# A decoder layer on one core: all head pairs in blocks of two, turned inside the scores' banks, and similarities as three fp32r products

## The chip, the cores and the metric

The kernel runs on one core of a Trainium2 chip. The metric is device microseconds of one execution, as the median of the runs. Before the change it is 157.99 us over 3 runs (157.64, 157.99 and 158.17).

The engines go by these names: PE is TensorE (its weight loads are PEld), DVE VectorE, ACT ScalarE, POOL GpSimd, and SP issues most DMAs. PE writes only to PSUM, which here is eight banks of 128 partitions x 512 fp32 values.

## The reference

Three sublayers, each on a layer norm of x (shape 2 x 256 x 128) and added to x:

```
x = x + attn(layernorm(x))        # 16 heads of 64; softmax(q k^T / 8) v, then w_o
x = x + xattn(layernorm(x), ctx)  # ctx: 2 x 512 x 128
x = x + ffn(layernorm(x))         # 8 experts of 512 hidden, top 2 by a router
# xattn:
sim  = sigmoid(beta + alpha * C X^T)            # 512 x 256 for each batch
mask = one_hot(argmax over the 512 contexts)
out_k = ((sim * mask) X + C) / (sum of mask + 1)
out  = X + sim^T out_k
```

All data are fp32. The argmax decides which context row a token is added to, so the similarities enter it with their full precision.

## The kernel before, in words

**The attention.** A *step* `s` is a pair of heads of one batch: 8 pairs x 2 batches = 16 steps. A *unit* `u` is one head of a step, so there are 32. For each step PE projects queries and keys (`project`, L658, into one PSUM bank, copied to `qk` by DVE in `copy_qk`, L1031) and makes the scores of both units (`scores`, L677). For each unit DVE takes the row maxima (`row_max`, L1042), ACT the exponentials with their sums (`exponentials`, L490), DVE the reciprocals (`reciprocal`, L1047), POOL multiplies (`normalise`, L338), PE transposes the four 128 x 128 quarters (`turn`, L692), ACT copies them out of PSUM (`copy_turned`, L499) and PE multiplies them with the values (`attend`, L702). DVE copies the result to `oT` (`copy_two`, L1055, for two steps; `copy_o`, L1051, for one), and `project_out` (L718) multiplies it with `w_o`.

**The banks.** While five blocks run, scores of unit u stand in one of four banks, later in one of three (`score_bank`, L158). Every unit is turned into the same bank, `bank_turned = bank[3]` (L137), so `turn(u)` waits until `turn(u - 1)` has been copied (L694). Bank 4 is a score bank in the blocks and later serves the cross attention together with `bank_m`.

**The order of the work.** Each engine has one program, written out by hand; an instruction that waits on a semaphore holds all that stand behind it on its engine. The first ten steps go as five *blocks* k of two steps (`WIDE = 5`; PE at L894, ACT at L552, POOL at L415, DVE at L1237). In a block PE does both steps' scores, then the attention products of the two steps before, and then turns the block's four units with a projection, a piece of the values (`project_v`, L637) or of the output projection between one turn and the next. ACT starts copying turned units between the third and the fourth unit's exponentials. The last six steps go singly (L925), with the attention products two steps and the turns one step behind the scores; batch 0's cross attention is threaded into steps 10 to 15.

**The cross attention.** The context is transposed in `turn_context` (L735) and copied to `ctxT` (L1163). After batch 0's output projection (`residual`, L1059, and the layer norm), `turn_tiles(2)` transposes the tokens, `copy_x2nT` (L506) copies them, `similarity` (L750) makes one fp32 product of 128 x 512 for each tile of 128 tokens, DVE copies it to `sims` (L1073), and two paths leave it. `sim_exponential` (ACT), `offset_exponential` (POOL), `largest` and `choose` (DVE) find the argmax, `weight_token` (DVE) and `one_hot` (POOL) prepare `aggregate` (PE). `similarity_turned` (PE), `simT_tanh` (ACT) and `sigmoid` (POOL) make the weights for `cross_out` (PE, L784). DVE's `context_rows` and `cross_residual` stand between and behind.

**The experts.** For batch 0 and then for batch 1, PE makes hidden layers as three fp32r products of split operands (`hidden`, L816) and output layers (`expert_out`, L864; `expert_out_split`, L838). Batch 1's output projection ends in the first of these, and its cross attention is threaded through them. POOL splits W1 in the blocks (`split_hi`, `split_lo`, L323 and L327) and W2 in `split_second` (L366): two matrices in block 4, one in step 10, and three behind batch 1's masks. SP reloads a W1 buffer once it is split (L281), and all W2 loads stand behind those in its queue.

## Time and profile before

| | |
|---|---|
| median of 3 runs | 157.99 us |
| the profiled execution | 157.87 us |
| its span, first to last instruction | 155.9 us |
| PE busy | 149.8 us (96%) |
| DVE, ACT, POOL busy | 96.8, 87.6, 87.4 us (62, 56, 56%) |
| DMA | 8.36 MB, 54 GB/s |

The span runs from the first to the last instruction of the profiled execution; 2 us of the execution lie around it. The busy time of PE counts matmuls with modelled ends, so it also covers pauses in the matmul stream. "xN" in a row is the number of instructions in it; an fp32 matmul is two of them (two passes), a transposition or an fp32r product is one. The names behind a line number are the tiles that are written and read.

### The profile page before, as it was taken

The page shows a single profiled execution, that of the slowest core. Times are in us where ns is not written, and L with a number is a line of the kernel's source. Part 1 is how long each engine was busy: PE and PEld are TensorE (multiplying, and loading weights), DVE is VectorE, ACT ScalarE, POOL GpSimd, SP SyncE. Part 2 cuts the span into 40 slices and gives each one's busy share as a digit, 9 for nine tenths or more (in the row PEclk, how much of TensorE's full clock was granted, in tenths as well). Part 3 has the DMA queues.
Part 4 walks back from the last instruction along what each step waited for, and adds up shares of the span by engine and source line. Part 5 has one row for each costly group of instructions (what it writes and reads, how often), then busy time and mean ns, then how long its engine had stood idle before and what let it go on. Part 6 is the DMA issues. An engine that isn't in the chain of part 4 may idle for free.

```text
span 155.9 us, 3258 instructions
## 1 busy us (share of the span) xinstructions
PE 149.8 (96%) x1105; PEld 122.1 (78%) x1105; DVE 96.8 (62%) x265; ACT 87.6 (56%) x247; POOL 87.4 (56%) x141
## 2 busy tenths in 40 slices
PE   6998999999999999999999999999999999999993
PEld 6673667667567796566678878969999999999993
DVE  0577577584857528879885553746645666656913
ACT  3119577493855816498835828469662355446540
POOL 1435959779695982978835500103798105636740
DMA  4999240289100000000000000000000000250001
GB/s 115 234 261 355 51 139 0 67 231 341 43 0 0 4 0 0 0 0 4 2 0 0 4 0 2 4 0 0 0 4 0 0 0 4 60 177 2 4 0 34
DMA packets 15951, 8.36 MB, mean 54 GB/s; under 512 B 7312, under 2 KB 14656, under 8 KB 15936
## 3 DMA queue, kind: packets, MB, share of 16 engines
q1 hardware_dynamic: 15664, 8.04, 19.5%
q8 instruction: 9, 0.15, 0.4%
q10 hardware_dynamic: 272, 0.13, 0.3%
q14 instruction: 6, 0.05, 0.1%
HBM read 7.89 MB, written 0.27 MB: 52 GB/s over the span
## 4 chain that ended last, share of the span: by engine, by line
PE 83%; DVE 7%; ACT 3%; POOL 2%; DMA 2%; issue 1%; ACTq 0%; POOLq 0%
PE bank L881 12%; PE bank L698 10%; PE bank L673 8%; PE bank L714 7%; PE bank L687 7%; PE bank L833 5%; PE bank L834 5%; PE bank L835 5%; PE bank L730 5%; DVE nmax L1044 4%; PE bank L655 3%; PE bank L756 2%; PE bank L779 2%; PE bank L789 2%; PE bank L852 2%; PE bank L854 2%
## 5 line engine op out<-in xcount | busy, mean ns | idle before, releaser
L341 POOL TENSOR_SCALAR probs<-probs,rden 128x256 f32<-128x256 f32 x64 | 29.9, 484 | 19.9 <-DVE rden L1049 19.8
L495 ACT ACTIVATE probs<-bank,nmax 128x256 f32<-128x256 f32 x64 | 29.6, 477 | 13.9 <-DVE nmax L1044 13.9
L545 ACT ACTIVATE hid<-bank,b1s 128x256 f32<-128x256 f32 x64 | 25.2, 477 | 17.0 <-PE bank L835 17.0
L503 ACT ACTIVATE probsT<-bank 128x512 f32<-128x512 f32 x32 | 19.1, 598 | 18.5 <-PE bank L698 18.3
L1044 DVE TENSOR_REDUCE nmax<-bank 128x2 f32<-128x512 f32 x32 | 20.4, 680 | 5.4 <-PE bank L687 5.3
L698 PEld LDWEIGHTS bank<-ident,probs 128*128 128x128 f32 x128 | 14.0, 141 | 11.6 <-issue 5.8
L698 PE MATMUL bank<-ident,probs 128*128 128x128 f32 x128 | 20.0, 279 | 1.6 <-POOL probs L341 1.3
L881 PE MATMUL bank<-w,hid 128*128 128x128 f32 x160 | 19.6, 275 | 0.0
L833 PE MATMUL bank<-xThi,w1hi 128*128 128x256 f32 x64 | 19.2, 299 | 0.0
L881 PEld LDWEIGHTS bank<-w,hid 128*128 128x128 f32 x160 | 18.7, 192 | 0.5 <-issue 0.5
L834 PE MATMUL bank<-xTlo,w1hi 128*128 128x256 f32 x64 | 17.9, 279 | 0.0
L835 PE MATMUL bank<-xThi,w1lo 128*128 128x256 f32 x64 | 17.8, 279 | 0.0
L687 PE MATMUL bank<-qk 64*128 64x256 f32 x128 | 16.8, 394 | 0.0
L714 PE MATMUL bank<-probsT,v 128*64 128x256 f32 x128 | 16.5, 389 | 0.3 <-ACT probsT L503 0.3
L384 POOL CAST hid_hi<-hid 128x512 fp32r<-128x512 f32 x12 | 9.6, 802 | 12.3 <-ACT hid L545 11.7
L1035 DVE COPY qk<-bank 128x512 f32<-128x512 f32 x16 | 11.0, 690 | 8.7 <-PE bank L673 8.7
L673 PE MATMUL bank<-xaT,wqkv 128*128 128x256 f32 x64 | 16.4, 381 | 0.0
L335 POOL TENSOR_TENSOR rstd<-vare,half 128x2 f32<-128x2 f32 x6 | 4.3, 714 | 17.3 <-DVE vare L1021 17.3
L687 PEld LDWEIGHTS bank<-qk 64*128 64x128 f32 x128 | 11.4, 186 | 3.0 <-issue 1.7
L495 ACT ACTIVATION_READ_ACCUMULATOR probs<-bank,nmax 128x1 f32 x64 | 13.3, 208 | 0.0
L714 PEld LDWEIGHTS bank<-probsT,v 128*64 128x64 f32 x128 | 8.1, 136 | 6.6 <-issue 2.0
L1185 DVE TENSOR_TENSOR hid_lo<-hid,hid_hi 128x512 fp32r<-128x512 f32 x12 | 10.0, 848 | 4.3 <-POOL hid_hi L384 4.3
(118 smaller groups left out, 277.2 us busy)
## 6 DMA issues: line engine op xcount, KB each, us to landing
w1raw<-L_ffn_W SPq DMA_DIRECT2D x8, 256.0 KB, 3.9
w<-L_ffn_W SPq DMA_DIRECT2D x8, 256.0 KB, 4.5
wqkv<-L_attn_w_qkv SPq DMA_DIRECT2D x4, 256.0 KB, 4.7
wqkv<-L_attn_w_qkv SPq DMA_DIRECT2D x4, 128.0 KB, 3.6
ctx_sb<-ctx SPq DMA_DIRECT2D x1, 512.0 KB, 4.9
wo<-L_attn_w_o SPq DMA_DIRECT2D x1, 512.0 KB, 5.8
probsT<-rows SPq DMA_DIRECT2D x1, 384.0 KB, 4.5
probsT<-rows SPq DMA_DIRECT2D x1, 256.0 KB, 4.0
```

Source lines behind the costliest of these rows:

```text
L341: last = nc.gpsimd.tensor_scalar(probs[:, u % NP, t], probs[:, u % NP, t], rden[:, u, t:t + 1], 1.0, ALU.mult, ALU.mult)
L495: last = nc.scalar.activation(probs[:, u % NP, t], score_bank(u)[:, t * S:(t + 1) * S], ACT.Exp, bias=nmax[:, u, t:t + 1], accum_out=den[: ...
L545: last = nc.scalar.activation(hid[:, p % NHID, i], bank_hidden[p % 4][:, i * S:(i + 1) * S], ACT.Gelu, bias=b1s[:, c:c + 1])
L673: last = nc.tensor.matmul(proj_bank(s)[:, a * S:(a + 1) * S], wqkv[:, a, j * P:(j + 1) * P], xaT[:, b * S:(b + 1) * S], start=True, stop=True)
L687: last = nc.tensor.matmul(score_bank(u)[:, t * S:(t + 1) * S], qk[r, s % NQK, t * P:(t + 1) * P], qk[r, s % NQK, S:2 * S], start=True, sto ...
L698: last = nc.tensor.transpose(bank_turned[:, c * S + t * P:c * S + (t + 1) * P], probs[:, u % NP, t, c * P:(c + 1) * P], ident[:, :])
L714: last = nc.tensor.matmul(bank_o[hh * N:(hh + 1) * N, attended(s)], v[:, b * QT + c, h * N:(h + 1) * N], probsT[:, (2 * s + hh) % NPT, c], ...
L833: nc.tensor.matmul(dst, w1hi[:, e, cols], xThi[:, tok], start=True, stop=False)
L834: nc.tensor.matmul(dst, w1hi[:, e, cols], xTlo[:, tok], start=False, stop=False)
L835: last = nc.tensor.matmul(dst, w1lo[:, e, cols], xThi[:, tok], start=False, stop=True)
L881: last = nc.tensor.matmul(expert_bank(n, g)[:, g * P:(g + 1) * P], hid[:, (2 * n + c // 2) % NHID, c % 2, g * P:(g + 1) * P], w2[:, e, c], ...
L1044: nc.vector.tensor_reduce(nmax[:, u], score_bank(u).rearrange("p (t s) -> p t s", s=S), AX_X, ALU.max, negate=True).then_inc(max_ready, 1)
```

## The change

All 16 steps go in blocks of two, so there are eight blocks. Scores of a unit stand in one of five banks (units 0 to 19) or four (from unit 20 on), and the unit is turned into the very bank in which its scores stood. Scores therefore wait for the copy of the turned unit that had the bank. In each block all the other work of PE comes ahead of the four turns, which stand together at its end, and ACT does all four units' exponentials before its four copies. Batch 0's cross attention goes to blocks 4 to 7, the first five output pairs of batch 1 behind them. The context and the normalised tokens of the cross attention are each kept as a rounded fp32r part and the rest, and a similarity is three fp32r products. Three of the W2 splits move ahead of batch 1's masks on POOL.

The diff, cut to its core:

```diff
-    WIDE = 5
+    TWOS = STEPS // 2
...
-        ctxT = sb("ctxT", [P, B, K])
+        ctx_hi = sb("ctx_hi", [P, B, K], F32R)
+        ctx_lo = sb("ctx_lo", [P, B, K], F32R)
...
-        def score_bank(u):
-            return (bank[0], bank[1], bank[2], bank_x)[u % 4] if u < WIDE_UNITS else bank[u % 3]
+        def unit_bank(u):
+            return bank[u % 5] if u < FIVE_BANKS else bank[u % 4]
...
             # POOL
+            for k in range(TWOS):
                 normalise(u)
                 normalise(u + 1)
                 normalise(u + 2)
+                normalise(u + 3)
                 if 2 * k < E:
                     split_hi(2 * k)
                     split_lo(2 * k)
                     split_hi(2 * k + 1)
                     split_lo(2 * k + 1)
+                if k == 4:
+                    split_second(0)
+                    root(2)
                     split_second(1)
+                if k == 5:
+                    offset_exponential(0)
+                    offset_exponential(1)
                     one_hot(0)
+                    one_hot(1)
+                if k == 6:
+                    sigmoid(0)
+                    sigmoid(1)
+                if k == 7:
                     root(3)
             root(4)
+            for m in range(2, 5):
+                split_second(m)
             offset_exponential(2)
...
             # ACT
             def copy_x2nT(b):
-                nc.scalar.activation(xnT[:, b * S:(b + 1) * S], bank_m[:, 0:S], ACT.Copy).then_inc(x2nT_ready, 1)
+                nc.scalar.activation(xThi[:, b * S:(b + 1) * S], bank_m[:, 0:S], ACT.Copy).then_inc(x2hi_ready, 1)
...
+            for k in range(TWOS):
                 exponentials(u)
                 exponentials(u + 1)
                 if k == 0:
                     copy_v(1)
+                if k == 5:
+                    copy_x2nT(0)
                 exponentials(u + 2)
+                if k == 1:
+                    copy_xaT(1)
+                exponentials(u + 3)
+                if k == 5:
+                    sim_exponential(0)
+                    sim_exponential(1)
                 copy_turned(u)
-                exponentials(u + 3)
                 copy_turned(u + 1)
                 copy_turned(u + 2)
                 copy_turned(u + 3)
+                if k == 5:
                     simT_tanh(0)
                     simT_tanh(1)
+            copy_x3nT(0)
+            router_tanh(0)
...
             # PE
             def scores(s):
-                if s > 2 * WIDE - 1:
-                    pe.wait_ge(exp_ready, 2 * s - 1)
+                if 2 * s + 1 >= FIVE_BANKS + 4:
+                    pe.wait_ge(pT_ready, 2 * s - 2)
                 elif s >= 2:
-                    pe.wait_ge(exp_ready, 2 * s - 2)
+                    pe.wait_ge(pT_ready, 2 * s - 3)
...
             def turn(u):
                 pe.wait_ge(probs_ready, u + 1)
-                if u >= 1:
-                    pe.wait_ge(pT_ready, u)
...
             def similarity(t):
-                nc.tensor.matmul(bank_cross[t % QT][:, :], xnT[:, t * P:(t + 1) * P], ctxT[:, t // QT], start=True, stop=True)\
-                    .then_inc(sim_psum, 1)
+                nc.tensor.matmul(dst, xThi[:, tok], ctx_hi[:, b], start=True, stop=False)
+                nc.tensor.matmul(dst, xThi[:, tok], ctx_lo[:, b], start=False, stop=False)
+                nc.tensor.matmul(dst, xTlo[:, tok], ctx_hi[:, b], start=False, stop=True).then_inc(sim_psum, 1)
...
+            for k in range(TWOS):
                 scores(s)
                 scores(s + 1)
                 if k == 0:
                     project_v(1)
                     project_v(2)
                 else:
                     attend(s - 2)
                     attend(s - 1)
+                if k == 1:
+                    turn_tiles(1, xn)
+                if k == 5:
+                    turn_tiles(2, xn)
+                if k < 7:
+                    project(s + 2)
+                if k < 4:
+                    project_v(k + 3)
+                if k == 4:
+                    project_out(0, 0, PAIRS)
+                if k == 5:
+                    similarity(0)
+                    similarity(1)
+                if k == 6:
+                    aggregate(0)
+                if k < 7:
+                    project(s + 3)
+                if k == 3:
+                    project_v(7)
+                if k == 7:
+                    cross_out(0)
+                turn(u)
+                turn(u + 1)
+                turn(u + 2)
+                turn(u + 3)
                 if k in (1, 2):
                     turn_context(k - 1)
                 if k == 3:
                     turn_b1()
+                if k == 5:
+                    similarity_turned(0)
                     similarity_turned(1)
+            project_out(1, 0, 3)
+            turn_tiles(3, xn)
             project_out(1, 3, 3)
+            logits(0)
             attend(STEPS - 2)
+            attend(STEPS - 1)
             hidden(0)
+            project_out(1, 6, 2)
             hidden(1)
             hidden(2)
             hidden(3)
...
             # DVE
+            def rest_x2(b):
+                dve.wait_ge(x2hi_ready, b + 1)
+                nc.vector.tensor_tensor(xTlo[:, tok], bank_m[:, 0:S], xThi[:, tok].bitcast(F32), ALU.subtract)\
+                    .then_inc(x2_split, 1)
...
             def copy_context(b):
-                nc.vector.tensor_copy(ctxT[:, b], bank_m[:, :]).then_inc(ctxT_ready, 1)
+                after(done(nc.vector.tensor_copy(ctx_hi[:, b], bank_m[:, :])))
+                nc.vector.tensor_tensor(ctx_lo[:, b], bank_m[:, :], ctx_hi[:, b].bitcast(F32), ALU.subtract)\
+                    .then_inc(ctxT_ready, 1)
...
```

DVE's program goes by blocks too. A block is now: the first three maxima, the first reciprocal, the fourth maximum, the second reciprocal, the copy of two steps' attention results, the third reciprocal, the first q/k copy, the fourth reciprocal, a piece of the values, the second q/k copy, and in blocks 1 and 2 the context. The layer norm of batch 1 is applied at the end of block 0 instead of ahead of it. In block 5 the tokens' layer norm is applied first, `rest_x2(0)` stands before the third reciprocal, the copies of the similarities before the second q/k copy, and both searches for the largest at the end; in block 6 the two `weight_token` stand before the fourth maximum and `context_rows(0)` at the end. `cross_residual(0)` and what follows from it come behind block 7.

## Rows read from the trace of the kernel before

**Rows 1.** The page: PE's busy time (part 1), the chain by engine (part 4)

```profile
PE 149.8 (96%) x1105; PEld 122.1 (78%) x1105; DVE 96.8 (62%) x265; ACT 87.6 (56%) x247; POOL 87.4 (56%) x141
...
PE 83%; DVE 7%; ACT 3%; POOL 2%; DMA 2%; issue 1%; ACTq 0%; POOLq 0%
```

**Rows 2.** The chain of waits, block 2: start us, us, engine, line, instructions

```profile
28.45 1.93 PE bank L687 x16
30.38 1.88 PE bank L714 x16
32.26 0.59 PE bank L742 x4
32.85 0.44 PE bank L698 x4
33.28 0.86 PE bank L673 x4
34.15 0.54 PE bank L698 x4
34.69 0.86 PE bank L655 x2
```

**Rows 3.** The timeline, blocks 0 and 2: start us, us, [idle time before]

```profile
9.43 2.00 PE L687 MATMUL bank<-qk 64*128 64x256 f32 x16
...
10.14 0.93 DVE L1028 TENSOR_SCALAR xn<-xr,mv,rstd 128x128 f32<-128x128 f32 x2
...
29.55 1.89 DVE L1044 TENSOR_REDUCE nmax<-bank 128x2 f32<-128x512 f32 x3 [0.90 <-PE bank L687]
...
30.27 0.47 ACT L495 ACTIVATE probs<-bank,nmax 128x256 f32<-128x256 f32 x1 [1.19 <-DVE nmax L1044]
...
31.61 1.84 POOL L341 TENSOR_SCALAR probs<-probs,rden 128x256 f32<-128x256 f32 x4 [1.29 <-DVE rden L1049]
...
33.32 0.60 ACT L503 ACTIVATE probsT<-bank 128x512 f32<-128x512 f32 x1 [0.20 <-PE bank L698]
...
34.03 0.42 PEld L698 LDWEIGHTS bank<-ident,probs 128*128 128x128 f32 x4 [0.28 <-issue]
```

**Rows 4.** The chain of waits, from block 4 to the routing weights' turn

```profile
48.39 1.87 DVE nmax L1044 x3
...
66.84 0.58 ACT probsT L503
...
78.62 1.99 PE bank L779 x16
...
82.21 1.79 PE bank L789 x16
...
98.07 0.22 PE bank L805 x2
```

**Rows 5.** The chain of waits: an fp32 similarity pair, and one fp32r product

```profile
64.24 1.91 PE bank L756 x4
...
100.43 0.12 PE bank L833
```

**Rows 6.** Groups by line: busy us, mean ns of one, idle before

```profile
L329 POOL TENSOR_TENSOR w1lo<-w1raw,w1hi 128x512 fp32r<-128x512 f32 x8 | 10.2, 1269 | 0.3
...
L1185 DVE TENSOR_TENSOR hid_lo<-hid,hid_hi 128x512 fp32r<-128x512 f32 x12 | 10.0, 848 | 4.3 <-POOL hid_hi L384 4.3
...
L363 POOL TENSOR_SCALAR mask<-iota_k,idxf 128x512 f32<-128x512 f32 x4 | 6.3, 1577 | 2.3 <-DVE idxf L1089 2.3
...
L516 ACT ACTIVATE expn<-sims,nab 128x512 f32<-128x512 f32 x4 | 3.1, 809 | 1.1 <-DVE sims L1078 1.1
...
L1165 DVE COPY ctxT<-bank 128x512 f32<-128x512 f32 x2 | 1.4, 681 | 0.0
```

**Rows 7.** Windows: busy us (instructions) of PE, PEld, DVE, ACT, POOL; clock; DMA

```profile
70.00:80.00 10.00, 9.71 (x72) 6.90 (x69) 8.58 (x24) 7.52 (x25) 8.20 (x13) 1.00 0.01 2
```

**Rows 8.** Who waited for whom: total us, times, longest

```profile
POOL expn L347 <- ACT expn L516: 6.8, 1, 6.8
```

More of the change, by code:

```diff
@@ L136, in decoder_layer @@
         bank = [stack.enter_context(nc.psum_tensor(f"bank{n}", [P, 512], F32)) for n in range(8)]
-        bank_turned = bank[3]
         bank_proj, bank_o, bank_m = bank[5:8]
@@ L150, in v_bank @@
             return bank_o if n in (1, 3) else bank_m
-        bank_first = [bank_m, bank_turned]
+        bank_first = [bank_m, bank[3]]
         def proj_bank(s):
             return bank_x if s == 1 else bank_proj
-        def score_bank(u):
-            return (bank[0], bank[1], bank[2], bank_x)[u % 4] if u < WIDE_UNITS else bank[u % 3]
-        def attended(s):
-            return slice(s % 2 * S, (s % 2 + 1) * S) if s < 2 * WIDE - 2 else slice(0, S)
+        def unit_bank(u):
+            return bank[u % 5] if u < FIVE_BANKS else bank[u % 4]
         def expert_bank(n, g):
@@ L413, in _ @@
             scale_queries(2)
-            for k in range(WIDE):
+            for k in range(TWOS):
                 u = 4 * k
-                if k == WIDE - 1:
+                if k == 4:
                     scale_and_offset()
@@ L460, in _ @@
             sigmoid(3)
-            for m in range(3, len(SPLIT)):
-                split_second(m)
+            split_second(5)
             root(5)
@@ L494, in exponentials @@
                 for t in range(QT):
-                    last = nc.scalar.activation(probs[:, u % NP, t], score_bank(u)[:, t * S:(t + 1) * S], ACT.Exp,
+                    last = nc.scalar.activation(probs[:, u % NP, t], unit_bank(u)[:, t * S:(t + 1) * S], ACT.Exp,
                                                 bias=nmax[:, u, t:t + 1], accum_out=den[:, u, t:t + 1])
@@ L551, in _ @@
             copy_v(0)
-            for k in range(WIDE):
+            for k in range(TWOS):
                 u = 4 * k
-                if k == 1:
-                    copy_xaT(1)
                 exponentials(u)
@@ L893, in _ @@
             project(1)
-            for k in range(WIDE):
+            for k in range(TWOS):
                 s, u = 2 * k, 4 * k
@@ L1232, in _ @@
             copy_qk(1)
-            layernorm_apply(1, xr, xn)
-            dve.wait_ge(const_ready, 2)
-            nc.vector.tensor_copy(xm[:, :, D:D + 2], ones[:, :].unsqueeze(1).to_broadcast([P, QT, 2])).then_inc(ones_ready, 1)
-            for k in range(WIDE):
+            for k in range(TWOS):
                 s, u = 2 * k, 4 * k
+                if k == 5:
+                    layernorm_apply(2, xr, xn)
                 row_max(u)
@@ L1242, in _ @@
                 reciprocal(u)
+                if k == 6:
+                    weight_token(0)
+                    weight_token(1)
                 row_max(u + 3)
@@ L1246, in _ @@
                     copy_v(2)
-                else:
+                elif k < 6:
                     copy_two(s - 2)
+                if k in (0, 6):
+                    copy_qk(s + 2)
+                if k >= 6:
+                    copy_two(s - 2)
+                if k == 5:
+                    rest_x2(0)
+                reciprocal(u + 2)
+                if 0 < k < 6:
+                    copy_qk(s + 2)
+                reciprocal(u + 3)
+                if k < 4:
+                    copy_v(k + 3)
+                if k == 4:
+                    residual(0)
+                if k == 5:
+                    copy_similarity(0)
+                    copy_similarity(1)
+                if k < 7:
+                    copy_qk(s + 3)
+                if k == 0:
+                    layernorm_apply(1, xr, xn)
+                    dve.wait_ge(const_ready, 2)
+                    nc.vector.tensor_copy(xm[:, :, D:D + 2],
+                                          ones[:, :].unsqueeze(1).to_broadcast([P, QT, 2])).then_inc(ones_ready, 1)
                 if k in (1, 2):
```

201 lines of the change are left out of this document (35 added, 166 removed).

## The prediction

> **What bounds the kernel now.** I read the page first: TensorE (PE) is busy 96% of the span, and 83% of the chain that ended last is PE [rows 1]. Busy time hides waits here, so I went to the chain in order of time. From 98.07 us on it stays on PE until the last few us [rows 4]: the experts' part can only be shortened by giving PE less to do. Before that, in the attention, the chain leaves PE again and again, and what a wait costs is read from the length of the same piece with and without it. Four transpositions of a unit ("a turn") take 0.44 us straight behind other transpositions, but 0.54 behind a projection [rows 2]. The timeline says why: every turn writes the one bank `bank[3]`, so it waits for ScalarE (ACT) to copy the turn before it. That copy runs from 33.32 to 33.92, the next turn's load starts at 34.03 [rows 3]. A second kind of wait is the softmax itself. In block 2 the scores start at 28.45; the maxima (VectorE, DVE) follow at 29.55, the exponentials at 30.27, the normalisations (GpSimd, POOL) at 31.61 [rows 2, 3]. In blocks 2 and 1 PE has enough else to do; in block 4 the chain leaves PE for DVE at 48.39 [rows 4]. From 66.84, where batch 0's cross attention meets the single steps, ACT, DVE and POOL hold the chain for most of 8 us [rows 4]; PE still shows 9.71 of 10 us busy there, at a granted clock of 1.00, the upper of its two levels (2.4 GHz) [rows 7].
>
> **The change, part by part.** I lay out PE's new order from prices in the rows, then ask of each block which wait ends after PE's other work.
>
> *PE's prices* [rows 2, 4]: scores of two steps 1.93, their attention products 1.88, a projection 0.86, a value piece 0.86, a turn 0.44 (four times in a row now: 1.76), context transpositions 0.44 behind turns (0.59 behind attention products, and I keep those 0.15 for whatever follows the products now), aggregate 1.99, cross output 1.79; 16 passes of 128 columns cost 1.79, so a pair of the output projection 0.45. The 0.44 needs no wait between turns: each now has its own bank, and the one thing it waits for is the normalised unit. The Trainium skill ("TensorE: Matmul & The Clock Gate", Part 4: PE-mode transpose) puts a 128x128 transposition at about 275 ns within a kernel; by that a block's 16 would cost an estimated 4.4 us instead of 1.76. Four in 0.44 contradict it here, and the row is used.
>
> *Sum of work* from the first scores (9.43) to the routing weights' turn (98.07 before): block 0: 1.93 + three value pieces 2.58 + two projections 1.72 + 1.76 = 8.0. Block 1, with two token transpositions (0.22, half a turn), one context: 9.0. Block 2: 8.7. Block 3 (two value pieces, the small bias turn 0.2): 9.4. Block 4 (eight output pairs, 3.6): 11.0. Block 5 (tokens 0.22, two similarities 1.4, eight transpositions of them 0.88): 9.9. Block 6: 9.4. Block 7: 7.5. Then eight output pairs, tokens, logits (0.5), two attention products and four hidden groups of six products at 0.12 [rows 5]: 9.1. Together 82.0, against 98.07 - 9.43 = 88.6 now [rows 3, 4]. The difference, 6.6 us, is waits that are removed, and 0.5 of similarities; new waits come off it.
>
> *New waits.* Relative to a block's start S, rows 2 and 3 give: maxima from S + 1.1, exponentials from S + 1.8, 0.92 a unit, normalised units at 4.1, 5.0, 5.9 and 6.9 (POOL 0.92 each). PE's filler ends near S + 6.4, so the turns end at 8.2 and never wait in a plain block. Scores now wait for the copy of the turned unit instead of its exponentials; behind them in PE's queue stands everything. The copies (0.60 each) start at S + 6.95; the first is done at 7.55, the third at 8.75, and the next block's two score groups want them at about 8.2 and 9.2: no wait, 0.4 us to spare.
> - Block 0: the normalisation of batch 1 (0.93 [rows 3]) leaves the front of DVE's queue, so maxima start half a us sooner; a value piece waits 0.1 for ACT.
> - Block 1: batch 1's tokens are copied behind three units' exponentials: 0.2 for the value piece.
> - Blocks 2 and 3: the context copy on DVE becomes a copy (0.68) [rows 6] and a subtraction. The nearest row for the latter is 0.85 (same shape, from SBUF); from below the copy's 0.68. I take 0.85, it being a subtraction to fp32r. These 1.6 us start with the block, so the first maximum comes at 1.65 instead of 1.1. The second projection waits for a q/k copy that is queued behind the third reciprocal: 0.45 and 0.5.
> - Block 4: none; it loses the 0.5 that it has.
> - Block 5: DVE's subtraction of the token halves (0.42, half of that 0.85) waits for ACT, and behind it stand a reciprocal and a q/k copy: 0.25.
> - Block 6: block 5's two similarity exponentials on ACT (0.81 each) [rows 6] stand before its turned copies, which end 1.3 us into block 6; the second scores wait 0.2 and the first 0.2. DVE ends the search for the largest at about S + 2.4, so the exponentials start at 3.1; the masks on POOL (1.58 each) [rows 6] end at 4.05, still in time for the first normalisation at 4.55. The last unit is normalised at 9.6, its turn wants it at 9.5. In all 0.7.
> - Block 7 and the end: 0.35, from the last copies and DVE's context rows, which end as the first maximum is wanted.
>
> Together 2.5. POOL's moved work costs nothing: the splits of W1 (two subtractions of 1.27 [rows 6] and two roundings of half that, 3.8 us a block) end 1.9 into the next block, 1.3 before a normalisation is due; if that cover went, every us beyond it would come to the turns after another 2.2. SP's later W1 and W2 loads wait for these splits, which end no later than now in blocks 0 and 1. Three W2 splits (of the same size, 5.7) move behind the fifth inverse root, into the 6.8 us in which POOL waits for the second batch's exponentials [rows 8]; without that cover they would hold its masks, and the aggregate behind them.
>
> *Similarities.* Two now take 1.91 on PE [rows 5], 0.95 each. Three fp32r products of 512 columns are not in the trace: from 256 columns at 0.12 [rows 5] 0.7; if 512 columns ran at fp32's pass (half of a 0.86 value piece [rows 2]) 1.3. The product's kind is that of the 0.12 row, so 0.7: 0.25 saved four times, two of them (0.5) behind 98.07. The ends move the sum by +2.4 us at most. The second batch's subtraction on DVE (0.42) lies beside PE's hidden group and bias products.
>
> *Sum*: 6.6 - 2.5 = 4.1, and 0.5 behind: 4.6 off the profiled execution's 157.87 us, 153.3; the runs' median stands 0.12 above that execution, so **153.4 us**. A measurement can tell 0.3% (0.5 us) from no change.
>
> **Rivals.**
> 1. *The queues bind more.* In blocks 1 to 3 DVE has four maxima (2.5), four copies at 0.69 (2.8), reciprocals (0.6) and a context (1.6), 7.5 of 8.8 us, so late maxima may cost 0.5 to 0.6 more in each of six blocks: 153.4 + 3.3 = 156.7. For it: the 0.4 us of slack above. Against: block 2's own timeline keeps its terms. Chance 0.16. In the other direction, waits that overlap (1.6 of the 2.5 gone) give 151.8: 0.08.
> 2. *The change gives back what it takes*, because PE's busy 96% is the true work and the 0.54s return as waits of turns for the normalisation: 158.0. Against it is the 0.44 with no wait. Chance 0.07.
> 3. *Slower: batch 0's cross attention in blocks 5 and 6.* With whole blocks there is less else to run there: if the two exponentials and two tanhs on ACT (four at 0.8 [rows 6], 3.2) and the search on DVE (four passes at 0.68 with their small steps, an estimated 3.6) all stand bare between score groups, 6.8 replaces my 0.95: 159.2. It decides from 4.6 us beyond my forecast on. For it: 66.84 ff. is where PE waits today, and any delay of the similarity copies passes undiminished to block 6's scores. Against: most of it falls under 5 us of PE work in the rest of block 5. Chance 0.10.
> 4. *Slower: the clock falls.* Turns now go round five, then four banks, with PE pausing before each. If the granted clock fell to 1.2 GHz for block 6, its 9.4 us of work would double: 162.8. The Trainium skill ("TensorE: Matmul & The Clock Gate", A second HAM failure mode: psum-queue depth-cycling) has such a fall where banks are cycled with short pauses. The trace does not agree so far: 1.00 through today's waits [rows 7]. Chance 0.03.
>
> **How the numbers follow.** Forecast as summed, 152.2 to 155.5: 0.56. Faster takes it, both halves of rival 1: 0.80; same 0.07; slower 0.13. The range reaches from all but 0.7 of the waits gone (151.6) to the edge of no change (157.5), which takes in the 2.4 us of the similarities' upper end and leaves rivals 3 and 4 out.
>
> **What would show it.** Right: turns of 0.44 in fours, with no idle for POOL or ACT before them in blocks 1 to 4; blocks of about 8.1, 9.2, 9.2, 9.9 and 11.0 us; the weights' turn near 94.0; a similarity's three products in 0.7. Wrong: scores that wait for the turned copies in most blocks (rival 1), a chain on ACT and DVE across blocks 5 and 6 (rival 3), a clock below 1.00 (rival 4), or the same length from the weights' turn to the end with the similarities at 1.3.

## The result, and the profile after

The changed kernel takes **153.93 us** (median of 4 runs, 153.78 to 154.28); the kernel before, run beside it, 158.08 (157.64 to 158.19). The ratio is 0.9745 [0.9718, 0.9772]. The forecast was 153.4, within 151.6 to 157.5. The profiled execution took 153.79 us, with a span of 152.0. Line numbers in the rows of a run, here and below, are those of that run's kernel.

The page after, parts 1, 4 and 5; it answers to [rows 1]:

```profile
PE 146.7 (97%) x1109; PEld 124.9 (82%) x1109; DVE 101.2 (67%) x265; ACT 86.1 (57%) x247; POOL 87.5 (58%) x141
...
PE 67%; DVE 15%; ACT 8%; POOL 3%; issue 3%; DMA 2%; POOLq 0%
...
L666 PE MATMUL bank<-ident,probs 128*128 128x128 f32 x128 | 15.5, 273 | 0.1
```

PE's busy share hardly moved (96% to 97%), and its share of the chain fell from 83% to 67%: DVE and ACT now hold 23% of it. A reader who took the chain's shares for a verdict would call this kernel worse. The last line tells more: PE is idle for 0.1 us in all ahead of the 128 transpositions of the turns. The modelled ends of matmuls hide some of one wait: in block 7 the four turns take 2.23 us in PE's timeline instead of the 1.91 of the other blocks, since the last unit's normalisation (POOL) comes late.

Where the time went is read from the lengths of stretches. A block begins with its first scores (a row each in the timeline: 9.43 before and 9.32 after for block 0, and so on), the attention ends with the weights' turn (98.07 and 94.32 in the chain), the kernel with the last residual (153.98 and 149.83):

| stretch, us | before | after | difference |
|---|---|---|---|
| blocks 0 and 1 | 18.95 | 17.91 | -1.04 |
| blocks 2 and 3 | 18.83 | 18.97 | +0.14 |
| block 4 | 11.52 | 11.04 | -0.48 |
| from there to the weights' turn | 39.34 | 37.08 | -2.26 |
| from there to the end | 55.91 | 55.51 | -0.40 |
| sum | 144.55 | 140.51 | -4.04 |

The chain of waits after, from block 1 to the weights' turn and at the end: start us, us, engine, line, instructions. It answers to [rows 2] and [rows 4]:

```profile
16.84 1.99 DVE xn L978 x2
...
25.12 1.75 PE bank L666 x16
...
27.34 0.70 DVE ctx_hi L1117
28.06 0.69 DVE ctx_lo L1118
28.76 0.61 DVE nmax L994
...
32.35 0.70 DVE qk L985
33.05 0.14 issue
33.18 1.10 PE bank L643 x4
34.28 1.75 PE bank L666 x16
...
48.19 1.88 PE bank L680 x16
50.07 1.06 PE bank L643 x4
...
57.01 1.96 DVE xn L978 x2
58.96 0.61 DVE nmax L994
...
62.72 0.50 PE bank L724
63.21 0.23 PE bank L725
...
80.75 3.67 POOL probs L338 x8
84.46 0.66 PE bank L666 x4
...
94.32 0.22 PE bank L774 x2
...
149.48 0.35 DVE xr L1176
```

Three things are to be seen. Four turns stand in a row in 1.75 us, 0.44 each: the 0.54 of [rows 2] is gone. An fp32r product of 512 columns takes 0.23 us. And the chain leaves PE for each of blocks 1, 2, 3 and 5 at DVE's front: a layer norm of 2 us (L978), or the context's copy and subtraction, stands ahead of the block's first maximum. It also leaves PE in block 0 (from 10.51 us on) and from 75.41 to 84.46, in block 7.

From 66.84 us on the kernel before had its chain on ACT and DVE (the prediction names POOL too, but that chain has no piece of POOL between 66.84 and 74.48). In the same stretch PE is now busy throughout. The windows view after, same stretch and columns as [rows 7]:

```profile
70.00:80.00 10.00, 10.00 (x80) 8.04 (x78) 8.30 (x25) 6.41 (x23) 6.21 (x11) 1.00 0.01 2
```

### The profile page after: what moved, and what is told of

Its sections match the earlier page's. It is cut to its first block, busy times and chain, and to the rows that moved or that the text cites. A ratio compares the mean times of both kernels' runs of the same rounds, so it can differ in the third digit from the quotient of the medians.

```text
span 152.0 us, 3239 instructions
## 1 busy us (share of the span) xinstructions
PE 146.7 (97%) x1109; PEld 124.9 (82%) x1109; DVE 101.2 (67%) x265; ACT 86.1 (57%) x247; POOL 87.5 (58%) x141
## 4 chain that ended last, share of the span: by engine, by line
PE 67%; DVE 15%; ACT 8%; POOL 3%; issue 3%; DMA 2%; POOLq 0%
PE bank L848 12%; ACT probs L481 8%; PE bank L643 6%; PE bank L800 5%; PE bank L666 5%; PE bank L801 5%; PE bank L802 5%; PE bank L696 5%; PE bank L680 4%; PE bank L657 3%; DVE nmax L994 3%; DVE xn L978 3%; POOL probs L338 2%; PE bank L748 2%; PE bank L819 2%
## 5 line engine op out<-in xcount | busy, mean ns | idle before, releaser
L338 POOL TENSOR_SCALAR probs<-probs,rden 128x256 f32<-128x256 f32 x64 | 29.4, 479 | 15.3 <-DVE rden L999 15.3
L489 ACT ACTIVATE probsT<-bank 128x512 f32<-128x512 f32 x32 | 16.6, 599 | 13.4 <-PE bank L666 13.4
L643 PE MATMUL bank<-xaT,wqkv 128*128 128x256 f32 x64 | 16.9, 389 | 0.3 <-DVE qk L985 0.3
L643 PEld LDWEIGHTS bank<-xaT,wqkv 128*128 128x128 f32 x64 | 11.3, 189 | 6.7 <-issue 5.7
L657 PE MATMUL bank<-qk 64*128 64x256 f32 x128 | 16.1, 390 | 0.0
L666 PEld LDWEIGHTS bank<-ident,probs 128*128 128x128 f32 x128 | 14.4, 141 | 1.5 <-POOL probs L338 0.6
L666 PE MATMUL bank<-ident,probs 128*128 128x128 f32 x128 | 15.5, 273 | 0.1
L680 PE MATMUL bank<-probsT,v 128*64 128x256 f32 x128 | 15.6, 385 | 0.0
L481 ACT ACTIVATION_READ_ACCUMULATOR probs<-bank,nmax 128x1 f32 x64 | 13.8, 215 | 0.0
```

The costliest lines, as they stand in the source:

```text
L338: last = nc.gpsimd.tensor_scalar(probs[:, u % NP, t], probs[:, u % NP, t], rden[:, u, t:t + 1], 1.0, ALU.mult, ALU.mult)
L481: last = nc.scalar.activation(probs[:, u % NP, t], unit_bank(u)[:, t * S:(t + 1) * S], ACT.Exp, bias=nmax[:, u, t:t + 1], accum_out=den[:, ...
L643: last = nc.tensor.matmul(proj_bank(s)[:, a * S:(a + 1) * S], wqkv[:, a, j * P:(j + 1) * P], xaT[:, b * S:(b + 1) * S], start=True, stop=True)
L657: last = nc.tensor.matmul(unit_bank(u)[:, t * S:(t + 1) * S], qk[r, s % NQK, t * P:(t + 1) * P], qk[r, s % NQK, S:2 * S], start=True, stop ...
L666: last = nc.tensor.transpose(unit_bank(u)[:, c * S + t * P:c * S + (t + 1) * P], probs[:, u % NP, t, c * P:(c + 1) * P], ident[:, :])
L680: last = nc.tensor.matmul(bank_o[hh * N:(hh + 1) * N, s % 2 * S:(s % 2 + 1) * S], v[:, b * QT + c, h * N:(h + 1) * N], probsT[:, (2 * s + ...
```

## The experiments

Twelve more kernels were run. Ratios are to the kernel before, run beside each on the same chip; times in us from different chips differ by some tenths for the same kernel, so ratios are compared.

| kernel | us | ratio, 95% interval |
|---|---|---|
| the change | 153.93 | 0.9745 [0.9718, 0.9772] |
| e1: change, similarities in fp32 | 153.74 | 0.9746 [0.9733, 0.9759] |
| e2: before, similarities in fp32r | 158.64 | 1.006 [1.0046, 1.0073] |
| e3: before, units turned in their own banks | 160.49 | 1.0184 [1.0168, 1.02] |
| e4: change, units turned in one bank | 191.55 | one execution |
| e5: change, a W2 split later | 153.74 | 0.9728 [0.9711, 0.9745] |
| e6: change, context rounded by ACT | 153.42 | 0.9716 [0.9703, 0.9729] |
| e7: change, tokens copied sooner | 154.04 | 0.9766 [0.9749, 0.9783] |
| e8: e5, e6 and e7 | 153.39 | 0.9724 [0.9709, 0.974] |
| e9: change, first q/k copy sooner | 153.78 | 0.9748 [0.9732, 0.9763] |
| e10: e8, e9 and two more moves on DVE | 152.84 | 0.968 [0.9667, 0.9693] |
| e11: e10, similarities in fp32 | 153.19 | 0.9712 [0.9698, 0.9725] |
| e12: e10, a projection sooner | 153.79 | 0.9735 [0.972, 0.9749] |

### Which part of the change brings the gain

**e1**, the change without the products:

```diff
-                nc.tensor.matmul(dst, xThi[:, tok], ctx_hi[:, b], start=True, stop=False)
-                nc.tensor.matmul(dst, xThi[:, tok], ctx_lo[:, b], start=False, stop=False)
-                nc.tensor.matmul(dst, xTlo[:, tok], ctx_hi[:, b], start=False, stop=True).then_inc(sim_psum, 1)
+                nc.tensor.matmul(dst, xnT[:, tok], ctxT[:, b], start=True, stop=True).then_inc(sim_psum, 1)
```

> The changed kernel with its similarities as one fp32 product again, so without the subtractions on DVE. My theory: the three products are worth 0.25 us on PE four times (1.0), but they cost DVE 0.69 at the start of blocks 2 and 3, where PE waits about 0.8 us for a q/k copy behind it, and some 0.3 in block 5. Without them PE loses 1.0 and gets back 0.7 + 0.7 + 0.3: 153.2 us (152.6 to 153.8), as fast or faster than the change. Rival: the products carry a quarter of the gain; then it is 154.7 or more.

Measured: 0.9746 against the change's 0.9745. The 153.74 us lie in the theory's range, but the kernel before took 157.63 beside it, and by the ratio nothing is won: not the theory's 0.7 for leaving the products out, nor the rival's quarter of the gain for having them. The products bring nothing here. The trace says why: in e1 the stretch from the first scores to the weights' turn is 84.44 us, 0.56 shorter than after the change (blocks 2, 3 and 5 by 0.14, 0.18 and 0.31), and the end 0.40 longer. What batch 0's products cost is about what batch 1's save.

**e2**, the products alone, in the kernel before:

```diff
-                nc.vector.tensor_copy(ctxT[:, b], bank_m[:, :]).then_inc(ctxT_ready, 1)
+                after(done(nc.vector.tensor_copy(ctx_hi[:, b], bank_m[:, :])))
+                nc.vector.tensor_tensor(ctx_lo[:, b], bank_m[:, :], ctx_hi[:, b].bitcast(F32), ALU.subtract)\
+                    .then_inc(ctxT_ready, 1)
...
                 if i == 11:
+                    rest_x2(0)
                     add_normalised(0)
```

> The kernel before with the three fp32r products alone. My theory: PE saves 1.0 us, but batch 0's similarities now wait for DVE's subtraction behind a copy (about 1.0), and the context's subtraction costs 0.1 in two blocks: 158.2 us (157.4 to 158.8), no difference that can be told. Rival: the products carry a quarter of the gain or more; then 157.0 or less.

Measured: 158.64, slower by 0.6%, which is clear of noise where the theory expected no difference that can be told. The timeline of e2, PE's row for the first product, with the idle time before it in brackets:

```profile
65.48 0.50 PE L759 MATMUL bank<-ctx_hi,xThi 128*128 128x512 f32 x1 [1.02 <-DVE xTlo L1130]
```

PE waits 1.02 us for DVE's subtraction, which stands behind two maxima and a copy. The step with the similarities takes 7.40 us instead of 6.46 and blocks 1 and 2 grow by 0.15 each, while the end is 0.45 shorter. So the 0.5 of the prediction's *Similarities* is real behind the weights' turn and paid for ahead of it, in both orders.

**e3**, the banks alone, in the order of the kernel before:

```diff
-            return (bank[0], bank[1], bank[2], bank_x)[u % 4] if u < WIDE_UNITS else bank[u % 3]
+            return bank[u % 5] if u < WIDE_UNITS else bank[u % 4]
...
-                if s > 2 * WIDE - 1:
-                    pe.wait_ge(exp_ready, 2 * s - 1)
+                if 2 * s + 1 >= WIDE_UNITS + 4:
+                    pe.wait_ge(pT_ready, 2 * s - 2)
                 elif s >= 2:
-                    pe.wait_ge(exp_ready, 2 * s - 2)
+                    pe.wait_ge(pT_ready, 2 * s - 3)
...
-                if u >= 1:
-                    pe.wait_ge(pT_ready, u)
...
-                        last = nc.tensor.transpose(bank_turned[:, c * S + t * P:c * S + (t + 1) * P],
+                        last = nc.tensor.transpose(score_bank(u)[:, c * S + t * P:c * S + (t + 1) * P],
```

> The kernel before in its own order, with each unit turned in the bank of its scores. My theory: in the blocks the 0.1 us that three of four turns wait for the copy before them goes (0.3 a block), but the single steps' scores now wait for the copy of a unit that was turned just ahead of them, some 0.75 in three or four steps: 157.5 us (156.5 to 158.5), so the banks alone bring little. Rival: the one bank of the turns was the whole cause; then 154 to 155.5.

Measured: 160.49, slower by 1.8%; both missed. In the blocks the banks do what they should: blocks 0 to 4 take 47.57 us instead of 49.30. The single steps give it back more than twice: 43.31 us from step 10 to the weights' turn instead of 39.34. The chain of e3 there:

```profile
72.70 0.50 ACT probsT L502
73.20 0.14 issue
73.33 1.16 PE bank L686 x8
...
77.50 0.62 ACT probsT L502
78.11 0.14 issue
78.25 1.13 PE bank L686 x8
```

Each of these scores starts 0.14 us behind the copy of a unit that was turned just before it: in a single step the bank comes free one copy too late. PE waits 3.8 us in all for such copies (4 times), about the 4.0 that the single steps lose.

The blocks of e3 say something more. They win 1.73 us in the old order, with projections between the turns; the change without the products (e1) wins 1.70 in the same blocks. So over these blocks the new order adds nothing to what the banks give.

**e4**, the new order with all turns in one bank:

```diff
         def unit_bank(u):
-            return bank[u % 5] if u < FIVE_BANKS else bank[u % 4]
+            return (bank[0], bank[1], bank[2], bank_x)[u % 4] if u < FIVE_BANKS else bank[u % 3]
...
             def turn(u):
                 pe.wait_ge(probs_ready, u + 1)
+                if u >= 1:
+                    pe.wait_ge(pT_ready, u)
...
-                        last = nc.tensor.transpose(unit_bank(u)[:, c * S + t * P:c * S + (t + 1) * P],
+                        last = nc.tensor.transpose(bank_turned[:, c * S + t * P:c * S + (t + 1) * P],
```

> The changed kernel's order with all units turned in one bank, and scores in four and then three banks. My theory: in a row of four turns each waits for the copy before it (0.60 and two hand-overs, about 0.75 us), three times in eight blocks, 18 us, and in blocks 5 to 7 the second scores wait for exponentials on top, up to 7: 172 to 179 us. Rival: the order alone brings the gain and the banks are incidental; then 156 or less.

Measured: 191.55 us, beyond either. The timeline of e4, PE, three turns of a block:

```profile
42.99 0.60 PE L669 MATMUL bank<-ident,probs 128*128 128x128 f32 x4
44.37 0.63 PE L669 MATMUL bank<-ident,probs 128*128 128x128 f32 x4 [0.78 <-ACT probsT L490]
45.78 0.63 PE L669 MATMUL bank<-ident,probs 128*128 128x128 f32 x4 [0.78 <-ACT probsT L490]
```

A turn comes every 1.40 us instead of every 0.44, since nothing stands between the turns to hide the copy; PE's waits for it add up to 19.3 us (24 times). That is half of the 37.5 us by which the way to the weights' turn is longer than after the change. PE's scores wait another 5.8 us for exponentials (3 times), and a further part is the clock (see the last section); how the rest divides was not settled.

So as whole kernels neither part works alone: banks without the order lose 1.8%, though only in the single steps, and the order without the banks over 20%. Together they gain 2.55%, and the products add nothing to it. One rival was not run: eight blocks with units turned in their own banks, but the turns still spread between the projections. Whether the turns must stand together, or only the last steps must go in blocks, stays open.

### Which waits are left in the blocks

**e5** moves one W2 split on POOL behind batch 1's layer norm:

```diff
                     root(2)
-                    split_second(1)
...
                     root(3)
+            pool.wait_ge(norm_ready, 4 * QT)
+            split_second(1)
             root(4)
```

> The changed kernel with POOL's second W2 split moved from block 4's end to behind the normalisation of batch 0's second sublayer output, so that POOL runs nothing while DVE normalises block 5's tokens. My theory: DVE's two normalisations there last 1.96 us because POOL's split runs beside them; alone they last 0.6, the first maximum of block 5 comes about 0.5 us sooner after the scores, and the similarities with it: 153.4 us (153.0 to 153.8). Rival: their length has nothing to do with POOL, they stay near 2 us and the time does not move (153.9).

Measured: 0.9728 [0.9711, 0.9745], not told apart from the change by its time; the trace tells it apart. The timeline after the change, DVE's applications of the layer norm (L978) and POOL beside the second:

```profile
16.76 2.08 DVE L978 TENSOR_SCALAR xn<-xr,mv,rstd 128x128 f32<-128x128 f32 x2
...
57.01 1.96 DVE L978 TENSOR_SCALAR xn<-xr,mv,rstd 128x128 f32<-128x128 f32 x2 [0.23 <-POOL rstd L332]
...
56.92 0.61 POOL L369 CAST w2hi<-w 128x512 fp32r<-128x512 f32 x1
57.62 1.27 POOL L371 TENSOR_TENSOR w2lo_first<-w,w2hi 128x512 fp32r<-128x512 f32 x1
```

and the same application in the timeline of e5, where POOL stands still:

```profile
57.52 0.60 DVE L979 TENSOR_SCALAR xn<-xr,mv,rstd 128x128 f32<-128x128 f32 x2 [0.23 <-POOL rstd L332]
```

The same two instructions take 0.60 us alone and 1.96 beside a rounding and a subtraction of POOL, and they end (58.97) just behind POOL's subtraction (58.89). Block 5 takes 10.24 us instead of 10.55. It does so in e1 too, where the layer norm still takes 1.96 but the subtraction of the tokens (`rest_x2`) is left out, although the fp32 products last longer on PE. So the wait in block 5 needs both on DVE. The Trainium skill ("SBUF — State Buffer", Who interferes with whom) has a rule that fits: VectorE's `tensor_scalar` can take a port pair that it shares with GpSimd, and whichever of the two engines issues first holds it for its whole instruction while the other stands. The ends that coincide agree with it, and POOL's subtraction keeps its 1.27; which engine issued first, and the ports themselves, no run here shows.

**e6** has ACT round the context, and DVE subtract behind the second maximum:

```diff
+            def round_context(b):
+                act.wait_ge(ctxT_psum, b + 1)
+                nc.scalar.activation(ctx_hi[:, b], bank_m[:, :], ACT.Copy).then_inc(ctx_hi_ready, 1)
...
                 row_max(u + 1)
+                if k in (2, 3):
+                    copy_context(k - 2)
                 row_max(u + 2)
...
-                if k in (1, 2):
-                    copy_context(k - 1)
```

> The changed kernel with the context's rounded part made by ACT (which waits for maxima then), and DVE's subtraction behind the second maximum. My theory: PE's waits for the second projection in blocks 2 and 3 (about 0.8 each) go or nearly go, since exponentials take 0.92 a unit and maxima 0.63: 152.5 us (152.1 to 153.0). Rival: PE there waits for something else, a reciprocal or the normalisations, and it stays within 0.3 of 153.9.

Measured: 0.9716 [0.9703, 0.9729], which overlaps the change's interval. In the trace blocks 2 and 3 take 9.02 and 9.62 us instead of 9.17 and 9.80: 0.33 in all, where the theory had 1.4 (from 153.9 to 152.5).

**e7** copies batch 1's tokens one unit sooner on ACT:

```diff
-                exponentials(u + 2)
                 if k == 1:
                     copy_xaT(1)
+                exponentials(u + 2)
```

> The changed kernel with ACT's copy of batch 1's tokens one unit earlier in block 1. My theory: PE's wait of about 0.6 us before the value piece in block 1 goes, the later units still come in time: 153.3 us (153.0 to 153.7). Rival: the wait returns at the turns, which then wait for the third unit's normalisation: 153.9.

Measured: 0.9766 [0.9749, 0.9783], and block 1 is longer, 9.74 us instead of 9.48. The theory fell. The value piece starts sooner, but the copy pushes the third unit's exponentials back, and behind them DVE's third reciprocal, the q/k copy and the second projection. The chain of e7, block 1:

```profile
22.65 0.67 ACT probs L481 x3
...
23.42 0.70 DVE qk L985
24.12 0.14 issue
24.25 1.10 PE bank L643 x4
```

**e8** has these three edits together (their diffs stand above).

> The three edits together. My theory: they free different waits and add up, 0.5 + 1.4 + 0.6: 151.4 us (150.8 to 152.3). Rival: they overlap, since another engine's queue binds as soon as PE comes sooner: 152.5 or more.

Measured: 0.9724 [0.9709, 0.974]. The time is the rival's, its reason is not: the edits do add up. The lengths are those of the single edits, one by one: 9.74 us (block 1, e7), 9.03 and 9.62 (blocks 2 and 3, e6), 10.25 (block 5, e5). What failed are the theory's sizes: 0.3 won by e5, 0.3 by e6 and 0.3 lost by e7, where it had 0.5, 1.4 and 0.6 to win.

**e9** puts the first q/k copy ahead of the third reciprocal in blocks 1 to 4:

```diff
+                if 0 < k < 5:
+                    copy_qk(s + 2)
                 reciprocal(u + 2)
-                if 0 < k < 6:
+                if k == 5:
                     copy_qk(s + 2)
```

> The changed kernel with DVE's first q/k copy ahead of the third reciprocal in blocks 1 to 4. My theory: in blocks 2 and 3 PE's second projection waits for that copy and for nothing else, the third normalisation has 0.7 us to spare; both blocks shorten by 0.3 and 0.2: 153.4 us (153.0 to 153.8), block 2 from 9.17 to 8.9. Rival: the turns then wait for the later normalisation and both blocks keep their lengths.

Measured: 0.9748 [0.9732, 0.9763]: the rival's time, but not its reason. In e9's chain blocks 2 and 3 stay on PE and no turn waits. Block 2 takes 9.03 us instead of 9.17; its second projection no longer waits but still costs 1.10. Block 3 keeps its length, since its second value piece now takes 1.03 instead of 0.89.

**e10** has the edits of e5, e6, e7 and e9 and takes two more pieces of DVE's work from in front of a first maximum:

```diff
                 reciprocal(u + 2)
...
+                if k == 0:
+                    layernorm_apply(1, xr, xn)
...
+                if k == 7:
+                    add_normalised(0)
                 reciprocal(u + 3)
...
-                if k == 0:
-                    layernorm_apply(1, xr, xn)
...
                 if k == 6:
-                    add_normalised(0)
                     context_rows(0)
```

> The changed kernel with the quiet POOL in block 4, the context rounded on ACT, the tokens' copy one unit sooner, the q/k copy ahead of the third reciprocal, batch 1's layer norm applied in block 0 behind the third reciprocal (away from POOL's splits), and the residual's addition moved from block 6 to block 7. My theory: each engine's queue gives up one wait, block by block: block 1 from 9.48 to 9.0, block 2 to 8.8, block 3 to 9.4, block 5 to 10.2, block 7 0.3 less: 152.0 us (151.5 to 152.6). Rival: with one wait gone the next queue binds at almost the same time; then 153.0 or more.

Measured: **152.84 us, 0.968 [0.9667, 0.9693]**: faster than the kernel before and than the change, and between the theory's range and the rival's. Blocks 1, 2, 3 and 5 take 9.20, 9.02, 9.63 and 10.27 us instead of 9.48, 9.17, 9.80 and 10.55. Blocks 2, 3 and 5 have about the lengths that e6 and e5 gave them alone. Block 1 is the telling one: e7 alone made it longer and e9 alone left it as it was; with the layer norm out of the first maximum's way as well it is 0.28 shorter. No run moves the layer norm alone, so its own share is not shown. The chain of e10, block 2:

```profile
27.43 1.93 PE bank L665 x16
29.36 1.88 PE bank L688 x16
31.23 1.06 PE bank L651 x4
32.30 0.86 PE bank L633 x2
33.17 1.10 PE bank L651 x4
34.27 1.75 PE bank L674 x16
36.02 0.44 PE bank L716 x4
```

No wait is left in it, and still it is 9.02 us long: as long as block 2 before (9.05). The two projections take 1.06 and 1.10 us here. Before they took 0.86, in [rows 2], and 0.87, in the rest of that chain:

```profile
35.55 0.55 PE bank L698 x4
36.09 0.87 PE bank L673 x4
36.96 0.54 PE bank L698 x4
```

**e11** is e10 with e1's edit; the context's one copy stays on DVE at the end of blocks 1 and 2.

> The same edits on the kernel with fp32 similarities (no rounding of the context is needed there). My theory: with DVE's waits gone the three products are worth what PE saves, 0.4 behind the weights' turn and up to 0.4 in block 5, so this is slower than the version with products by 0.4 to 0.8: 152.6 us. Rival: they are worth nothing even so; then the two agree within 0.2.

Measured: 0.9712 [0.9698, 0.9725], 0.35 us slower than e10 run beside it, a little under the theory's 0.4 to 0.8. With the waits moved the products are worth a little: in the traces the two kernels are equal within 0.04 us up to the weights' turn, and e11's end is 0.2 longer. The two profiled executions show half of it: from the first scores to the end 139.82 us in e11, 139.65 in e10; the start of the kernel, where they differ by 0.36 the other way, varies from run to run.

**e12** asks whether the projections' price can be had back: e10, with the block's first projection ahead of the attention products in blocks 1 to 3 and its copy ahead of DVE's copy of two steps:

```diff
                 else:
+                    if k < 4:
+                        project(s + 2)
                     attend(s - 2)
                     attend(s - 1)
...
                 reciprocal(u + 1)
+                if 0 < k < 4:
+                    copy_qk(s + 2)
```

> The version with all waits taken out (152.84 us, ratio 0.968 to the kernel before), and in blocks 1 to 3 PE makes the block's first projection between the scores and the attention products, with its q/k copy ahead of the copy of two steps on DVE. There block 2 lasted 9.02 us without one wait in the chain: PE's own prices there are 1.06 for the projection behind the attention products and 1.10 for the one behind the value piece, whose weights begin to load 0.1 after the first q/k copy ends, against 0.86 in the kernel before. Theory: the 1.10 is a load that comes too late to be hidden, because the q/k copy ends just as PE runs out; with the copy done by 0.5 us sooner the second projection costs 0.86, so blocks 1 to 3 are shorter by 0.24 each, and 0.7 us go: 152.1. Rival: the price belongs to what stands behind attention products and behind values whatever was waited for; then blocks 1 to 3 stay within 0.1 of 9.20, 9.02 and 9.63, and the time within 0.3 of 152.8. A third way: DVE's copy of two steps comes later and holds the third reciprocal, so that the third turn waits, and the blocks grow by up to 0.4.

Measured: 0.9735 [0.972, 0.9749], by the ratios 0.9 us slower than e10, so neither the theory's time nor the rival's came. The chain of e12, block 2:

```profile
29.69 1.06 PE bank L651 x4
30.75 1.88 PE bank L688 x16
32.63 1.06 PE bank L633 x2
33.69 0.86 PE bank L651 x4
```

Nor was it the third way, since no turn waits in blocks 1 to 3. The second projection does come down to 0.86, as the theory has it, and the value piece, now right behind the attention products, goes up from 0.86 to 1.06, as the rival has it: block 2 takes 8.96 us, 0.06 less. Block 3 grows to 9.82, its second value piece now taking 1.10, and block 1 to 9.88, since its tokens are turned later and its value piece waits for ACT's copy of them.

## Why the prediction was right, and where its steps were not

The forecast missed by 0.5 us, and that is in part luck: six stretches came out 1.36 us longer than forecast in all and two 0.91 shorter. Term by term, with the forecast's work and waits of each block added up:

| stretch | forecast | after | e10 |
|---|---|---|---|
| block 0 | 8.1 | 8.43 | 8.43 |
| block 1 | 9.2 | 9.48 | 9.20 |
| block 2 | 9.15 | 9.17 | 9.02 |
| block 3 | 9.9 | 9.80 | 9.63 |
| block 4 | 11.0 | 11.04 | 11.04 |
| block 5 | 10.15 | 10.55 | 10.27 |
| block 6 | 10.1 | 9.29 | 9.29 |
| block 7 to the weights' turn | 16.95 | 17.24 | 17.14 |
| sum | 84.55 | 85.00 | 84.02 |

- **The turns at 0.44** were right: 1.75 for four, with no wait but that of block 7's last unit. That one is the wait that the forecast put at 0.35 in block 7; the turns there take 0.32 longer. The mean of 273 ns in the line of L666 is the duration of one pipelined record, and four of them pass in 0.44: a mean like that is no price. The Trainium skill ("TensorE: Matmul & The Clock Gate", Part 4: PE-mode transpose) has about 275 ns for one in a kernel, which agrees with the record and not with the time that passes.
- **"A projection 0.86"** failed. That is its price behind a turn. In blocks 2 and 3 the first now stands behind attention products (1.06), and in blocks 0, 2 and 3 the second, released by the q/k copy just as PE runs out, behind a value piece (1.10). The forecast had kept 0.15 for what follows the products, so it was short by 0.05 for the first and by 0.24 for the second. Block 2 before spent 0.59 + 0.44 + 0.54 + 0.55 + 0.54 on the context and the turns and now spends 1.75 + 0.44, 0.47 less; its projections cost 0.43 more. The banks' gain went there, and blocks 2 and 3 are no shorter than before. In e3, where the projections still stand behind turns, these two blocks are 0.32 and 0.22 shorter.
- **The waits of blocks 2 and 3** (0.45 and 0.5) had the right sum for that reason and the wrong cause. e6 takes the context's copies away from DVE's front and gains 0.15 and 0.18; the rest is the projections. The context's subtraction was mis-sized too: 0.69 us from PSUM, near its lower bound of 0.68, not 0.85.
- **"The normalisation of batch 1 (0.93) leaves the front of DVE's queue, so maxima start half a us sooner"** was half the story. It came in front of block 1's first maximum instead, beside POOL's splits of W1, where it takes 2.08. With block 5's layer norm (1.96) this is a term that was missing: up to 0.28 us in block 1 (e10, with e7's and e9's moves) and 0.31 in block 5 (e5).
- **Block 6's 0.7** did not come. The forecast let ACT's turned copies end 1.3 us into block 6. They ended 0.3 into it (67.79), since four in a row take 2.03 and not four times 0.60, and nothing waited. With this error the other way, the sum came out near. The timeline after:

```profile
66.04 2.03 ACT L489 ACTIVATE probsT<-bank 128x512 f32<-128x512 f32 x4
```

- **"A similarity's three products in 0.7"** was right (0.50 for the first behind a wait, then 0.23 each), and so nearly was the 0.5 behind the weights' turn (0.40). That batch 0's two would save another 0.5 was wrong: with DVE's splits they cost 0.56 more than fp32 products would (e1).
- **The sum of what is won** came from two sources. Blocks 0 and 4 are shorter by 1.48 and 0.48, where the chain had left PE, and blocks 1 to 3 longer by 0.58 in all (the chain had left PE in block 3 too, without a gain there); the single steps are shorter by 2.26, the softmax's latency hidden under a whole block's work. In blocks 0 to 4 together the banks are what pays: alone they win 1.73 there (e3). From step 10 on the banks alone lose 4.0, and there the order in blocks is what pays. The forecast's mechanism, waits removed, holds.
- **The rivals.** *The queues bind more* had the right mechanism at about a quarter of its 3.3 us: with DVE's queue cleared (e10), blocks 1, 2, 3 and 5 are 0.28, 0.15, 0.17 and 0.28 shorter. *Slower in blocks 5 and 6* did not come: 19.84 us there, less than the forecast's 20.25. *The clock falls* did not come either: the granted clock is 0.999 over the span. The Trainium skill's rule ("TensorE: Matmul & The Clock Gate", A second HAM failure mode: psum-queue depth-cycling) names cycled banks together with short idle times of PE. Here the banks are cycled but PE hardly pauses (0.1 us of idle time ahead of all turns), so this kernel is no test of it.

## What to carry to other kernels

Banks of their own for the units and an order that fills whole blocks with other work belong in one change: either half alone made this kernel slower. But look where: the banks alone won in the blocks what the whole change won there, and lost in the single steps. Price a matmul by what will stand in front of it, not by its mean: the same projection cost 0.86, 1.06 or 1.10 us here, and what was saved on one instruction came back on its neighbour. Small waits that stand one behind another are worth moving in one kernel: one by one the moves gained here at most 0.3%, which their intervals do not tell from nothing, and one made its block longer; together they gained 0.65%, which can be told. Most of that is the single gains added up; only block 1 needed several moves at once.

## What the runs showed of the hardware that was not expected

**An instruction of DVE lasts longer beside one of POOL.** DVE's layer-norm application of two tiles takes 0.60 us while POOL stands still, 0.75 beside POOL's normalisations (block 0 of e10, 15.23 us), and 1.96 and 2.08 beside its splits of 512 columns.

**The clock fell in the kernel that paused before most turns.** e4's windows: busy us (instructions) of PE, PEld, DVE, ACT and POOL, granted clock, DMA:

```profile
30.00:40.00 10.00, 7.67 (x49) 5.37 (x48) 4.42 (x9) 4.52 (x13) 3.88 (x5) 0.83 0.65 185
40.00:50.00 10.00, 7.64 (x48) 5.39 (x46) 4.59 (x9) 4.01 (x12) 6.54 (x11) 1.00 0.27 80
...
60.00:70.00 10.00, 9.85 (x66) 7.58 (x67) 4.43 (x11) 4.36 (x18) 4.34 (x10) 0.83 0.01 2
```

In five of the twelve stretches of 10 us from 10 to 130 the granted clock is 0.83 in the mean; PE had paused 0.78 us before most turns. Within such a stretch the fall is whole: from 62 to 64 us the granted clock is 0.50, that is 1.2 GHz, the lower level, and PE is busy throughout, after 1.82 us of work in the 4 us from 56 to 60. The scores of two steps that start at 60.88 take 3.30 us in PE's timeline, against 2.00 at the upper level. With 0.83 as a mix of full and half clock, a third of each stretch lay at the lower level, an estimated 1.7 us lost in each and 8.5 us in all. The profiled executions of all the other kernels show 0.999 or 1.000 over their spans. e4 is one execution, and not every row of such turns was followed by a fall (none behind those that end at 48 and 76 us), so that the pauses bring the fall is argued, not shown. A busy PE is no sign of a good clock: the stretch from 60 on shows 9.85 us busy of 10 because matmuls last longer at the lower one.
